# Tail of a conv-LSTM and expert layer: pooling in halves, row sums by accumulation, split copies, other search bounds

### What is the reference?

```python
x = x + conv_lstm(_ln_c(x), ...)              # 32 rows, one after the other
t = _to_tokens(x); n = _ln_t(t)               # (16, 1024, 64)
probs = softmax(einsum('bsd,ed->bse', n, gate_w) + gate_b, axis=1)   # over the tokens
vals, idx = top_k(probs.transpose(0, 2, 1), 8)                       # per image and expert
pooled = einsum('bked,bke->bed', gathered, topv)                     # 8 tokens, weighted
h = gelu([pooled, 1] @ weight1)               # 32 experts, 65 x 256
out = [h, 1] @ weight2                        # 257 x 64
outputs[b, idx] += out * topv                 # scattered to the tokens
x = t + outputs
```

### What was edited?

The searched bounds become one for each group: groups one and two search five tiles first and three later as before, groups three and four six and two. The pooling of group three is issued in two halves, the first ahead of the last transposes of picks. The multiplication that scales the pooled rows also accumulates their sums, in place of a reduction of its own. The transposes of the pooled rows go to two banks, groups one to three to one, group four to another; ScalarE copies the first bank in two operations, and VectorE the second in two.

```diff
--- before.py
+++ after.py
@@ -35,7 +35,8 @@
 H_TAPS, X_TAPS = range(3), range(3, 5)
 ROW_ABOVE, ROW_HERE = 3, 4
 EPS_CONV, EPS_FFN = 1e-6, 1e-5
-EARLY = 5
+
+EARLY = 5, 5, 6, 6
 BEST_EARLY = ((6, 2), (6, 3), (7, 2))
 YS = 4
 DMA = 16
@@ -161,11 +162,21 @@
         RB_BANKS = psum[1], psum[3], psum[7], psum[0]
         POOL_BANKS = psum[6], psum[3], psum[7], psum[2]
         IDLE_BANK = psum[2]
-        PT_BANK = psum[6]
+        PT_BANKS = psum[6:8]
         HID_BANKS = psum[0:2] + psum[4:6]
         HT_BANKS = psum[2:4] + psum[6:8]
         O_BANKS, OT_BANKS, OB_BANK = psum[0:2], psum[4:6], psum[0]
         Y_BANKS = psum[6:8] + psum[2:4] + [psum[1]] + psum[4:6] + [psum[0]]
+
+        def turned_pool(r, last):
+
+
+            cols = PT_BANKS[last][0:C, 0:128 if last else 128 * (NG - 1)]
+            return cols.rearrange("p (i a r n) -> p r a n i", a=2, r=2, n=E // 4)[:, r, :, :, :]
+
+        def pool_cols(r, last):
+            images = slice(QUAD * (NG - 1), B) if last else slice(0, QUAD * (NG - 1))
+            return pool_t[half(r), :, images].rearrange("p (a n) i -> p a n i", a=2)
 
         def ps_weights(n):
             return psum[W_BANKS[n]][:, GATES * (n % 2 if n < 2 else (n - 3) % 2 if n > 2 else 0):][:, 0:GATES]
@@ -635,9 +646,7 @@
             a.wait_ge(s_pooled_turned, 1)
             a.wait_ge(s_pool_room, 1)
             for r in range(2):
-                a.activation(pool_t[half(r), :, 0:B].rearrange("p (a n) i -> p a n i", a=2),
-                             PT_BANK[0:C, :].rearrange("p (i a r n) -> p r a n i", a=2, r=2, n=E // 4)[:, r, :, :, :],
-                             ACT.Copy).then_inc(s_pool_t, 1)
+                a.activation(pool_cols(r, 0), turned_pool(r, 0), ACT.Copy).then_inc(s_pool_t, 1)
             for k in range(4):
                 a.wait_ge(s_hidden, k + 1)
                 a.activation(hid[:, 2 * k:2 * k + 2, :].rearrange("p q h -> p (q h)"), HID_BANKS[k][:, :], ACT.Gelu) \
@@ -722,8 +731,8 @@
 
             def best_early(g):
 
-                v.wait_ge(s_scaled_logits, EARLY)
-                v.max(cands[:, g, 0:K], lg[:, g, 0:EARLY, :].rearrange("p t k -> p (t k)")).then_inc(s_early, 1)
+                v.wait_ge(s_scaled_logits, EARLY[g])
+                v.max(cands[:, g, 0:K], lg[:, g, 0:EARLY[g], :].rearrange("p t k -> p (t k)")).then_inc(s_early, 1)
 
             def stats1(u, a, b):
                 v.wait_ge(s_xtok, 2 * u + 2)
@@ -858,7 +867,7 @@
                                 RB_BANKS[g][:, 0:2 * TOK].rearrange("p (m t) -> p m t", t=TOK), ALU.mult) \
                     .then_inc(s_last_logits, 1)
                 v.wait_ge(s_last_logits, g + 1)
-                v.max(cands[:, g, K:2 * K], lg[:, g, EARLY:NT, :].rearrange("p t k -> p (t k)")).then_inc(s_top, 1)
+                v.max(cands[:, g, K:2 * K], lg[:, g, EARLY[g]:NT, :].rearrange("p t k -> p (t k)")).then_inc(s_top, 1)
                 v.wait_ge(s_top, 2 * g + 1)
                 v.max(top[:, g, :], cands[:, g, :]).then_inc(s_top, 1)
             def mark(g):
@@ -896,13 +905,15 @@
             v.wait_ge(s_rsum, NG)
             for g in range(NG):
                 v.wait_ge(s_pooled, g + 1)
-                v.tensor_scalar(pooled[:, g, :], POOL_BANKS[g][:, 0:C], rsum[:, g:g + 1], None, ALU.mult) \
-                    .then_inc(s_centered, 1)
-                v.wait_ge(s_centered, 3 * g + 1)
-                v.tensor_reduce(pmean[:, g:g + 1], pooled[:, g, :], AX.X, ALU.add).then_inc(s_centered, 1)
-                v.wait_ge(s_centered, 3 * g + 2)
+                v.tensor_scalar(pooled[:, g, :], POOL_BANKS[g][:, 0:C], rsum[:, g:g + 1], 0.0, ALU.mult, ALU.add,
+                                accum_out=pmean[:, g:g + 1]).then_inc(s_centered, 1)
+                v.wait_ge(s_centered, 2 * g + 1)
                 v.scalar_tensor_tensor(pooled[:, g, :], pmean[:, g:g + 1].to_broadcast([128, C]), -1.0 / C,
                                        pooled[:, g, :], ALU.mult, ALU.add).then_inc(s_centered, 1)
+            v.wait_ge(s_pooled_turned, 2)
+            v.wait_ge(s_pool_room, 1)
+            for r in range(2):
+                v.tensor_copy(pool_cols(r, 1), turned_pool(r, 1)).then_inc(s_pool_t, 1)
             for k in range(4):
                 v.wait_ge(s_hid_turned, k + 1)
                 v.tensor_copy(hid_t[:, 2 * k:2 * k + 2, :, :].rearrange("p q k j -> p (q k j)"), HT_BANKS[k][:, :]) \
@@ -1148,15 +1159,16 @@
                         ins = turn(PICK_BANKS[2 * (g % 2) + k][:, 128 * m:128 * m + 128], lg[:, g, 4 * k + m, :], 128)
                     ins.then_inc(s_picks_turned, 1)
 
-            def pool(g):
+            def pool(g, a=0, z=NT):
                 pe.wait_ge(s_picks_kept, 2 * g + 2)
                 pe.wait_ge(s_xtok_scaled, 2 * NT)
-                for m in range(NT):
+                for m in range(a, z):
                     for k in range(QUAD):
                         ins = pe.matmul(POOL_BANKS[g][E * k:E * k + E, 0:C], pick_t[:, g % 2, m, E * k:E * k + E],
                                         xtok[:, m, QUAD * g + k, :], start=m == 0,
                                         stop=m == NT - 1)
-                ins.then_inc(s_pooled, 1)
+                if z == NT:
+                    ins.then_inc(s_pooled, 1)
 
             turn_picks(0)
             stay_busy(7)
@@ -1165,8 +1177,9 @@
             turn_picks(1)
             turn_picks(2)
             pool(1)
+            pool(2, 0, NT // 2)
             turn_picks(3)
-            pool(2)
+            pool(2, NT // 2, NT)
             pool(3)
             pe.wait_ge(s_b1_in, 4 * DMA)
             pe.wait_ge(s_row_expert, 4)
@@ -1180,13 +1193,14 @@
             for g in range(NG):
                 if g == NG - 1:
                     first_bias(0)
-                pe.wait_ge(s_centered, 3 * g + 3)
-                ins = turn(PT_BANK[0:C, 128 * g:128 * g + 128], pooled[:, g, :], 128)
-            ins.then_inc(s_pooled_turned, 1)
+                pe.wait_ge(s_centered, 2 * g + 2)
+                ins = turn(PT_BANKS[g // (NG - 1)][0:C, 128 * (g % (NG - 1)):][:, 0:128], pooled[:, g, :], 128)
+                if g > 1:
+                    ins.then_inc(s_pooled_turned, 1)
             first_bias(1)
 
             pe.wait_ge(s_expert_w_in, 16 * DMA)
-            pe.wait_ge(s_pool_t, 2)
+            pe.wait_ge(s_pool_t, 4)
             for a in range(2):
                 for m in range(2):
                     for r in range(2):
```

### What does the profiler show before the change?

One profiled execution on the slowest core, in us unless ns is written; L12 is line 12 of the kernel. 1 busy time (PEld: TensorE's weight loads), 2 busy tenths in 40 slices (PEclk: granted clock), 3 DMA queues, 4 the chain that ended last, 5 costly groups with the idle time before them and its releaser, 6 DMA issues.

```text
span 202.2 us, 10852 instructions
## 1 busy us (share of the span) xinstructions
PE 178.2 (88%) x4675; PEld 146.5 (72%) x4675; DVE 165.6 (82%) x605; ACT 109.8 (54%) x265; POOL 125.9 (62%) x114
## 2 busy tenths in 40 slices
PE   0899995999989999999999999999988988998800
PEld 1688884988869987987988889788755767684200
DVE  0898797899999899899989978978989999246960
ACT  2554543775645566664666666666468796540000
POOL 4456259698997988989798799399168740000000
PEclk9999999999999999999999999999999999999985
DMA  5754332412423412333231351521550231000896
GB/s 122 169 116 112 79 85 57 109 55 78 89 76 89 110 53 61 99 66 107 63 107 44 82 140 38 138 59 53 144 122 0 80 98 38 6 3 24 239 356 216
DMA packets 29120, 19.12 MB, mean 95 GB/s; under 512 B 2464, under 2 KB 28048, under 8 KB 29072
## 3 DMA queue, kind: packets, MB, share of 16 engines
q1 hardware_dynamic: 27440, 15.87, 30.5%
q10 hardware_dynamic: 1632, 2.56, 4.1%
HBM read 14.12 MB, written 4.30 MB: 91 GB/s over the span
## 4 chain that ended last, share of the span: by engine, by line
PE 61%; DVE 21%; issue 6%; POOL 4%; DMA 2%; ACT 1%; SPq 0%; DVEq 0%; POOLq 0%
PE ps L947 40%; PE ps L938 10%; PE ps L1007 4%; DMA xc<-in_x 2%; DVE ps L715 2%; DVE tail_room L931 2%; DVE xtok L931 2%; DVE st L674 2%; DVE lg L872 2%; DVE x_split L867 2%; POOL r L404 2%; PE ps L1072 1%; DVE v L662 1%; POOL xc L382 1%; DVE cands L861 1%
## 5 line engine op out<-in xcount | busy, mean ns | idle before, releaser
L947 PE MATMUL ps<-x_split,w_hi 64*64 64x256 f16 x1000 | 49.9, 273 | 2.6 <-DVE fc L718 1.3
L947 PEld LDWEIGHTS ps<-x_split,w_hi 64*64 64x64 f16 x1000 | 25.1, 106 | 14.9 <-issue 8.1
L382 POOL TENSOR_TENSOR xc<-xc,h 128x256 f32<-128x256 f32 x31 | 22.7, 733 | 20.5 <-DVE h_lo L699 20.5
L715 DVE TENSOR_TENSOR ps<-sg_i,ps 64x256 f32<-64x256 f32 x62 | 26.7, 430 | 6.8 <-ACT ps L513 5.1
L947 PE MATMUL ps<-h_hi,w_hi 64*64 64x256 f16 x750 | 31.8, 271 | 0.0
L947 PE MATMUL ps<-h_lo,w_hi 64*64 64x256 f16 x750 | 31.8, 271 | 0.0
L947 PE MATMUL ps<-h_hi,w_lo 64*64 64x256 f16 x750 | 31.8, 271 | 0.0
L499 ACT ACTIVATE ps<-ps,bias 128x256 f32<-128x256 f32 x32 | 14.3, 447 | 30.1 <-PE ps L947 30.1
L947 PE MATMUL ps<-x_split,w_lo 64*64 64x256 f16 x500 | 24.5, 269 | 0.0
L938 PE MATMUL ps<-ident,xc 128*128 128x128 f32 x128 | 18.5, 288 | 6.7 <-DMA xc<-in_x 5.2
L674 DVE BATCH_NORM_STATS2 st<-ps 128x6 f32<-128x64 f32 x128 | 18.6, 217 | 5.7 <-PE ps L938 5.7
(11 more groups left out here) (130 smaller groups left out, 331.0 us busy)
## 6 DMA issues: line engine op xcount, KB each, us to landing
xc<-in_x SPq DMA_DIRECT2D x14, 256.0 KB, 3.7
rb_xr<-scratch SPq DMA_DIRECT2D x14, 256.0 KB, 4.3
w1s<-in_L_ffn_weight SPq DMA_DIRECT2D x8, 256.0 KB, 3.5
w2s<-in_L_ffn_weight SPq DMA_DIRECT2D x8, 256.0 KB, 3.6
rbf<-scratch SPq DMA_DIRECT2D x24, 64.0 KB, 2.3
out<-xtok SPq DMA_DIRECT2D x4, 256.0 KB, 5.2
out<-xtok ACTq DMA_DIRECT2D x4, 256.0 KB, 5.8
out<-tail_room SPq DMA_DIRECT2D x3, 256.0 KB, 4.4
```

Of the source, the lines that this page charges most:

```text
L382: p.tensor_tensor(here, here, h32[:, i % 2, :].rearrange("p (b w) -> p b w", w=W), ALU.add) \
L715: v.tensor_tensor(ps_ig[half(h), :], sg_i[half(1 - h), :], pre[G][half(1 - h), 0:COLS], ALU.mult) \
L947: ins = pe.matmul(pre[gate][to, 0:COLS], w[half(h), tap, C * GATE_ORDER[gate]:][:, 0:C], data[half(h)], start=first and m == 0, stop=s_don ...
```

### How fast was the old version?

| | us |
|---|---|
| median of 3 runs | 204.8 (203.93 to 204.84) |
| the profiled execution | 204.0 |
| its span | 202.2 |
| PE busy in the span | 178.2 (88%) |
| DVE busy in the span | 165.6 (82%) |
| DVE busy from 156.50 to 170.30 (searching and picking) | 13.24 of 13.80 |
| PE busy from 170.30 to 173.30 (last transposes and pooling) | 3.00 of 3.00 |
| DMA share from 186.00 to 202.20 (stores) | 0.80 |

### Faster or slower?

About level: a run takes 0.4% less time than it did.

| | before | after |
|---|---|---|
| median of 22 runs, us | 204.72 (203.76 to 206.54) | 203.74 (202.81 to 204.79) |
| ratio after to before | | 0.996, 95% interval 0.9944 to 0.9976 |
| the profiled execution, us | 204.0 | 204.11 |
| its span, us | 202.2 | 202.3 |

The change makes the kernel faster by 0.4%, 0.5 to 1.15 us by the interval. The two profiled executions have nearly the same span all the same. The reason is ahead of the change: the execution after reached the last state's multiplication 1.17 us later (152.50 against 151.33 us) although both kernels do the same work up to the third early search, just ahead of it; the 1.17 us are there at an earlier row of the recurrence too (141.30 against 140.13 us). So the traces are compared from a common point on, not from the start.

A forecast was written before the change was run, and what follows sets the result against it. The prediction took VectorE (search, marking and picks), then TensorE with the copies feeding it, as the limit; 0.13 + 0.1 + 0.05 + 0.25, about 0.5 us, gave 204.3 us, between 203.5 and 205.0, within 0.5% with chance 0.63.

The forecast's parts named there:

- Two search tiles: VectorE's serial search of largest logits: two tiles of 128 columns move ahead, taking 0.26 us out of the late work.
- Group four's longer early search: VectorE at the loop's end: statistics follow the search without idle time, so 0.13 us is paid back, net gain 0.13 us.
- Half of group three's pooling: TensorE behind the picks: about 0.5 us moves ahead, but group four needs both copies of its picks; 0.1 us counted.
- The mean without its reduction: Last transpose's weights, which waited 0.33 us for VectorE, are freed, but TensorE was full with first biases: 0.05 us.
- The split copy: First expert matmul: removes at most its 0.32 us wait for ScalarE, then the last biases set the start: 0.25 us.

### Why was the prediction right, and where its sum was not?

The forecast was 204.3 us, half a microsecond less than before, most likely within half a per cent; measured were 203.74 us, a ratio of 0.996 (0.9944 to 0.9976). The stated range, 203.5 to 205.0 us, was wider than the gain and held no gain at all as well. The main cause of the gain is that two things left the serial path of the tail. Two tiles of candidate search moved from behind the loop to its end, where they delay nothing: 0.27 us, between the first multiplication of the last logits and the last transposes of picks (13.77 to 13.50 us; 13.51 with the bounds changed alone). And three quarters of the pooled rows' columns are copied before group four's transpose ends: 0.32 us less from the first of these transposes to the expert matmuls (2.29 to 1.97 us in the kernel after, and 1.97 with the split alone). A further 0.18 us are shorter expert matmuls, whose cause stayed open. That makes 0.78 us with 0.02 from the pooling, and the stretch shrank from 27.66 to 26.88 us.

Step by step:

- *Two search tiles leave the late part and save 0.26 us.* Right: 256 instead of 384 columns take 428 instead of 561 ns, twice, and the stretch fell by 0.27.
- *Group four's longer early search comes back in full, 0.13 us.* This is the step that failed. The search before ended at 152.95 us and the statistics followed at 153.04, with no idle time shown, and this was read as a queue without slack. But the statistics read transposes, and these set their start: they begin 0.73 us behind the start of TensorE's transposes before (152.31 to 153.04) and 0.74 after (153.48 to 154.22). VectorE's wait for these transposes, which the trace records though no view prints it, was over 0.69 us behind their start before, after and with the bounds changed alone, and after the change that is at 154.17 us, while the search was still running. The search grew by 0.13 us into the remaining gap of 0.09 and into the overlap of two operations, and the statistics moved by 0.01 us. With the bounds alone the way from the last state to the first multiplication of the last logits stayed at 5.20 us. The room is now used up: the search's recorded end, 154.25 us, lies behind the start of the statistics.
- *Half of group three's pooling moves ahead, but ScalarE's copies of group four's picks hold the rest: 0.1 us instead of 0.5.* The mechanism was right, the size too large: 0.02 us (3.01 to 2.99 us). Before, group four's pooling was done 173.31 - 172.14 = 1.17 us behind the end of these copies, after, 174.19 - 173.04 = 1.15. Its first matmul stood 0.10 us behind the copies before (172.24 us by its own record), and that is what the 0.1 us was read from; after, 0.05 of it is left, and the pooling takes 0.03 us longer from there. TensorE now waits for them, 0.21 us by its row, instead of working on group three, and that is all. With the halves and the accumulated sums alone the piece took the same 2.99 us; with the whole change but the halves it took 3.02 us.
- *The mean without its reduction, 0.05 us.* Nothing. The accumulating form shortens VectorE's work on group four from 0.81 us (173.38 to 174.19) to 0.56 (174.26 to 174.82); but TensorE is busy with the first biases meanwhile, and group four's transpose began 1.09 us behind group one's in both kernels (173.25 to 174.34, 174.12 to 175.21). With the reduction put back into the changed kernel the stretch stayed at 26.88 us. The profile shows the accumulation as two instructions, 0.28 us and a read of the accumulator of 0.08 us. The Trainium skill, page "VectorE: DVE Perf Modes", section "Two Vector instructions with no wait between them", states that an operation with an accumulator output is two instructions, the main one and an accumulator read; the trace agrees.
- *The split copy takes away at most the wait of 0.32 us, 0.25 us counted, as the last biases then set the start.* The saving came, and it was 0.32 us; that the biases set the new start is not what the records show. By the chain the biases end at 176.15 us, 0.01 us ahead of the expert matmuls, but the end of a matmul is modelled. The last copy ends at 176.02, and from the end of the last copy to the first expert matmul it is 0.143 to 0.146 us in all ten kernels, with the split and without it. With all four copies on ScalarE the copies were done nearly 0.01 us earlier, counted from the last biases' first matmul, and the expert matmuls began 0.71 us behind that matmul instead of 0.72. So the last copy still sets the start, as far as 0.01 us in one trace can show it. The page "Perfetto Trace Analysis" of the Trainium skill, section "Summary: the profiler window per engine type", states that TensorE's ends are estimated and that a semaphore's way is hidden for TensorE as well as for VectorE and ScalarE. The trace agrees: the way from the copy's end (176.02 us) to the first weight load of the expert matmuls (176.13 us) stands in no row of the profile. That ScalarE did the last two copies as well in one run and the matmuls still started at 1.97 us shows that it is the earlier copying and not the second engine.
- *What was not foreseen:* the expert matmuls took 1.96 us instead of 2.14. Neither the bounds, the split, the sums nor added waits alone shorten them (2.25, 2.26, 2.26 and 2.17 us). They took 1.96, 1.96 and 2.04 us in the three kernels with group three in halves, but 2.04 us also in the whole change without halves; and three kernels in which TensorE runs the same instructions (the one before, the bounds alone, the sums alone) took 2.14, 2.25 and 2.26 us. A part of it may belong to the halves; the cause stayed open.

The sum was 0.53 us. It had 0.14 us too little for the bounds and 0.07 for the split, and 0.13 too much for pooling and sums, so that these misses nearly offset each other, which was luck; with the expert matmuls at their 2.14 us the trace would have shown 0.6 us. The 0.18 us that no step named make up most of what is left.

### What carries over to other kernels?

Before work is added ahead of an instruction that shows no idle time, look at when its operands came: a start that keeps its distance to another engine's work may be set there, even where the profile prints no wait, and here a search that was 0.13 us longer moved the start behind it by 0.01 us. When one copy gathers what several producers deliver, split it so that all but the last producer's share is moved early; here it took away a whole wait of 0.32 us, whichever of two engines did the rest. Moving work ahead of a wait gains only up to the next wait for the same data, here 0.02 us of the 0.5 us that moved.

### What did the runs show of the hardware?

The same 64 parts of the expert matmuls took from 1.96 to 2.25 us at full granted clock. The difference lies in their first third of a microsecond, as windows of 0.1 us of these instructions alone show (window, its length, busy time and count of TensorE and of its weight loads, granted clock, DMA share, GB/s), first of the kernel after, then of the kernel before:

```profile
176.13:176.23 0.10, 0.07 (x8) 0.10 (x14) 1.00 0.00 0
```

```profile
175.57:175.67 0.10, 0.07 (x4) 0.10 (x7) 1.00 0.00 0
```

In the first window the kernel after issues 14 weight loads, the one before 7, and the matmuls are 8 against 4. By the single records all ten kernels issue seven weight loads within 0.04 us of the first matmul, and the eighth then comes at once or behind a pause: at 0.04 us in the two kernels with 1.96 us, at 0.10 in the two with 2.04, at 0.20 and 0.23 in those with 2.14 and 2.17, and at 0.32 in the four with 2.25. The four with the longest pause agree in every start to 0.002 us. So the length of this stretch goes with one pause, and the pause is not a mere scatter. What decides it stays open: it is neither the clock, which is full in both kernels shown, nor the copies' end, which lies 0.14 to 0.15 us ahead in every kernel. It is worth knowing that a stretch of small packed matmuls can differ by 0.1 us with the same TensorE instructions, 2.14 against 2.25 us here, when parts of a change are worth no more than that.
